# The first loads of a graph attention kernel: W_lin's three blocks on ScalarE's queue, the x tiles alone on SyncE's, one more idle product on TensorE

## The chip, the cores and the metric

The kernel runs on one Trainium2 chip, on all eight cores of it, each with its own eighth of the batches (8 of 64). The cores don't talk to each other. The time is the device time in microseconds of the slowest core. All sizes below are for one core.

## What is computed

`reference` takes x (64 x 128 x 384), a 0/1 matrix adj (64 x 128 x 128) and the weights of two layers:

```python
h = maximum(layernorm(x), 0)
for l in range(2):
    m_left, m_right = h @ W_left[l].T, h @ W_right[l].T
    u_left, u_right = h @ m_left.T / temper, h @ m_right.T / temper
    u = u_left * adj_tri + u_left * diag_mask + u_right * adj_tri.T
    e = exp(u) * adj
    attention = e / (sum(e, axis=2) + 1e-10)
    h_lin = h @ W_lin[l].T + b_lin[l]
    h = relu(layer_norm(attention @ h_lin, ln_a[l], ln_b[l]))
return x + h
```

## The kernel before

The eight batches of a core form two groups of four; a layer of a group is a turn, so there are four turns. Each float32 operand of a product is split into a high and a low part (`HI`, `LO`, type float32r), and a product is made in three passes, HI x HI, HI x LO and LO x HI.

The order of work on each engine is written out by hand, one program per engine, and the engines meet only at semaphores. What this case is about is the first tenth of the program, up to the point where TensorE has work without a gap.

- **SyncE** (the SP program, L254 on) issues nearly all loads. Its first ones are four tiles of x of group 0 (`load_x0(b)`, L262, 192 KB each), the three row blocks of layer 0's W_lin (`load_lin0(c)`, L270, 192 KB each, tile `w_raw`), then W_left and W_right of layer 0 (`load_raw`, L258, 576 KB each), then the x tiles of group 1 and the rest. Each has its own semaphore. The order is x 0, x 1, lin 0, lin 1, x 2, lin 2, x 3.
- **ScalarE** (the ACT program) starts with `touch_root` (L645), an activation on one column that brings in the table of the square root. Then come the square roots of the variances of x 0 and x 1 (L638), the high parts of the first two transposed tiles (`x_turn`, L623), and the high part of lin 1 (L619).
- **VectorE** (the DVE program) takes the statistics of x 0 and of x 1 (L865, L869) before it normalises x 0 (reciprocal L873, L885) and then x 1. Next it casts lin 0 (`first_linear_high(0)`, L858) and makes the low parts of the transposed tiles (L892). Then it takes the statistics of x 2, casts lin 2 (L858), and only after that normalises x 2.
- **GpSimd** makes the low parts of the three W_lin blocks (L1272).
- **TensorE** (the PE program) first runs `warm(WARM)`, ten products of a tile of zeros whose result nobody reads (L316). Then it transposes x 0 and x 1 (`x_turn`, L324), runs the first 12 products of `first_linears` (L424), which need lin 0 and lin 1, and transposes x 2 (L324). After that it has the products with lin 2, the transposes of x 3, the other linears, the projections (L374), and so on.

The semaphore that SyncE waits for before it reuses a third of `w_raw` (`lin0_lo`) stands well behind these loads.

Of the kernel before, what the change touches and what calls it, by code (L numbers as in the profile page):

```python
# [5 lines left out]
def adj_gnn_kernel(nc, x, adj, adj_turned, W_left, W_right, W_lin_turned, b_lin, ln_a, ln_b, out):  # L6
# [9 lines left out]
    GROUP = 4  # L16
# [4 lines left out]
    CH = H // 128  # L21
# [4 lines left out]
    INV_TEMPER = 1.0 / float(H) ** 0.5  # L26
    DDOF = (H / (H - 1.0)) ** 0.5
    EPS_LN, EPS_IN, EPS_SUM = 1e-3, 1e-5, 1e-10
    WARM = 10
    HI, LO = 0, 1  # L30

    PASSES = ((HI, HI), (HI, LO), (LO, HI))
# [20 lines left out]
    with ctx:  # L53
        def sb(name, shape, dt=f32):
            return ctx.enter_context(nc.sbuf_tensor(name, shape, dt))
# [4 lines left out]
        def sems(name, n):  # L60
            return [sem(f"{name}{i}") for i in range(n)]


        w_raw = sb("w_raw", [128, RAWS, CH, H])
# [97 lines left out]
        lin0_loaded = sems("lin0_loaded", CH)  # L162
# [88 lines left out]
        def half_columns(half):  # L251
            return slice(half * H // 2, (half + 1) * H // 2)

        @block.sync  # L254
        def _(sp):
            def load_raw(n):
                layer, m = WEIGHTS[n]
                sp.dma_start(w_raw[:, n % RAWS], (W_left, W_right, W_lin_turned)[m][layer].rearrange(  # L258
                    "(c p) h -> p c h", p=128)).then_inc(raw_loaded[n], 16)

            def load_x0(b):
                sp.dma_start(x_in[0][:, b, :], x_g[0][:, b]).then_inc(x0_loaded[b], 16)  # L262

            def load_adj(g):
                sp.dma_start(adjT[:, g], adjT_g[g]).then_inc(adj_loaded[g], 16)
                sp.dma_start(adj_in[:, g], adj_g[g]).then_inc(adj_loaded[g], 16)


            def load_lin0(c):
                sp.dma_start(w_raw[:, 0, c], W_lin_turned[0][c * 128:(c + 1) * 128, :]).then_inc(lin0_loaded[c], 16)  # L270

            load_x0(0)
            load_x0(1)
            load_lin0(0)
            load_lin0(1)
            load_x0(2)
            load_lin0(2)
            load_x0(3)
            load_raw(1)
            load_raw(2)  # L280
            for b in range(GROUP):
                sp.dma_start(x_in[1][:, b, :], x_g[1][:, b]).then_inc(x1_loaded[b], 16)
                if b == 1:
                    sp.dma_start(bias_row[:, 0], b_lin[0:1, :].to_broadcast([128, H])).then_inc(bias_loaded, 16)
            load_adj(0)
            with nc.allow_non_contiguous_dma("a few hundred words, once"):
                sp.dma_start(a_col[:, :], ln_a[0].rearrange("(c p) -> p c", p=128)).then_inc(vec_loaded, 16)
                sp.dma_start(b_col[:, :], ln_b[0].rearrange("(c p) -> p c", p=128)).then_inc(vec_loaded, 16)
            for c in range(CH):
                sp.wait_ge(lin0_lo[c], 1)  # L290
            load_raw(RAWS)
            load_adj(1)
            sp.dma_start(bias_row[:, 1], b_lin[1:2, :].to_broadcast([128, H])).then_inc(row_loaded, 16)
            sp.dma_start(a_row[:, :], ln_a[1:2, :].to_broadcast([128, H])).then_inc(row_loaded, 16)
            sp.dma_start(b_row[:, :], ln_b[1:2, :].to_broadcast([128, H])).then_inc(row_loaded, 16)
            for n in range(RAWS + 1, len(WEIGHTS)):
                sp.wait_ge(weight_lo[n - RAWS], 1)
                load_raw(n)
            for done, count, g, first, end in OUT_PARTS:
                sp.wait_ge(done, count)  # L300
                if (g, first) == (1, 0):
                    sp.wait_ge(out_done_pool, 1)
                sp.dma_start(out_g[g][:, first:end], z[g][:, first:end, :]).then_inc(out_stored, 16)
            for half in range(2):
                own = half_columns(half)
                sp.wait_ge(out_done, 4 + half)
                sp.dma_start(out_g[1][:, GROUP - 1, own], z[1][:, GROUP - 1, own]).then_inc(out_stored, 16)
            sp.wait_ge(out_stored, 16 * STORES)

        @block.tensor  # L310
        def _(pe):
            def warm(products):

                pe.wait_ge(warm_ready, 1)
                for _ in range(products):
                    pe.matmul(bank[:, 3, 0:128], warm_tile[:, :], warm_tile[:, :], start=True, stop=True)  # L316
# [230 lines left out]

            warm(WARM)
            pe.wait_ge(const_ready, 1)
# [55 lines left out]
        def _(act):  # L605
# [30 lines left out]
            def x_square_root(g, first, end):  # L636
                act.wait_ge(x_moments, GROUP * g + end)
                act.activation(x_root[:, g, first:end], x_mv[:, g, first:end, 1], ACT.Sqrt,  # L638
                               bias=eps_col[:, 0:1]).then_inc(x_rooted, 1)
# [5 lines left out]
            def touch_root():  # L645

                act.wait_ge(eps_ready, 1)
                act.activation(table_touch[:, 1:2], eps_col[:, 0:1], ACT.Sqrt).then_inc(root_set, 1)
# [66 lines left out]
            def rectify(t, b, parts):  # L715
# [3 lines left out]
                for part in range(parts):  # L719
                    own = slice(part * H // parts, (part + 1) * H // parts)  # L720
                    act.activation(z[g][:, b, own], z[g][:, b, own], ACT.Relu).then_inc(out_rectified, 1)

            touch_root()
            x_square_root(0, 0, 1)
            x_square_root(0, 1, 2)
# [620 lines left out]
```

## Time and profile before

| | |
|---|---|
| time, median of 3 runs | 123.81 us (123.19 to 124.26) |
| span of the profiled execution, slowest core (core 5) | 121.6 us |
| spans of the eight cores | 120.4 to 121.6 us |
| moved by the DMA engines on core 5 | 8.63 MB, mean 71 GB/s |

The profile is of one execution, its spans taken from the first to the last instruction of a core. The median of the unprofiled runs lies 2.2 us above the span. TensorE's share is the largest. A row of the chain of waits or of the timeline begins with its start and its length in microseconds from the start of the core's span.

### The profile page before, as it was taken

Reading aid. Unit: us, or ns where it says so; the run is one execution under the profiler, and the core shown is the slowest. Engines: PE = TensorE matmul, PEld = TensorE weight load, DVE = VectorE, ACT = ScalarE, POOL = GpSimd, SP = SyncE. Lnnn points to the kernel's source line nnn. Section 1 sums busy time; section 2 is a strip of 40 time slices with the busy share of each in tenths; the row PEclk is TensorE's granted clock in tenths of the full one; section 3 lists DMA queues with packets and bytes.
Section 4 is the critical chain, followed back from the end, with each engine's and each line's share of the span. In section 5 each row is a group of like instructions: output and inputs, shape, how many; then the busy total and the mean of one; then the engine's idle time right before and its main releaser. Section 6 shows DMA issues by size and latency. Waiting matters only on the chain.

```text
span 121.6 us, 1895 instructions; the slowest of 8 cores (120.4 to 121.6 us)
## 1 busy us (share of the span) xinstructions
PE 113.3 (93%) x675; PEld 102.8 (84%) x675; DVE 93.3 (77%) x224; ACT 62.6 (51%) x132; POOL 12.7 (10%) x31
## 2 busy tenths in 40 slices
PE   6887999999999999999999999999999999999910
PEld 6856888878988888999988888999999999999700
DVE  0676587999976668776699989664977989778882
ACT  4142448495946515665454649636465414544650
POOL 6045000000000020000000030000002200022071
PEclk9999999999999999999999999999999999999995
DMA  3999967987810000000000000000000030300303
GB/s 99 149 262 263 341 175 162 280 122 135 258 49 3 5 0 0 0 0 0 0 5 0 0 0 0 0 0 5 0 0 3 0 129 5 129 0 0 129 0 129
DMA packets 8472, 8.63 MB, mean 71 GB/s; under 512 B 1296, under 2 KB 8464, under 8 KB 8464
## 3 DMA queue, kind: packets, MB, share of 16 engines
q1 hardware_dynamic: 8176, 8.33, 26.7%
q10 hardware_dynamic: 288, 0.20, 0.5%
q8 instruction: 5, 0.08, 0.3%
q14 instruction: 3, 0.02, 0.1%
HBM read 6.95 MB, written 1.57 MB: 70 GB/s over the span
## 4 chain that ended last, share of the span: by engine, by line
PE 85%; DMA 6%; DVE 2%; SPq 2%; issue 1%; POOL 1%; ACT 0%; DVEq 0%; ACTq 0%
PE bank L374 41%; PE bank L416 17%; PE bank L474 14%; PE bank L544 7%; DMA w_raw<-_L_gnn_W_lin_turned_dram 6%; PE bank L424 2%; PE bank L341 2%; PE bank L324 2%; SPq L262 1%; SPq L270 1%; DVE bank L1048 1%; POOL c_root L1278 0%; DVE bank L1037 0%; DVE z L885 0%; DVE w L858 0%
## 5 line engine op out<-in xcount | busy, mean ns | idle before, releaser
L374 PE MATMUL bank<-hT,w 128*128 128x512 f32 (+1 forms) x270 | 53.4, 350 | 0.0
L374 PEld LDWEIGHTS bank<-hT,w 128*128 128x128 f32 x270 | 43.3, 188 | 6.3
L669 ACT ACTIVATE nT<-bank 128x512 fp32r<-128x512 f32 (+1 forms) x30 | 15.2, 511 | 15.9 <-PE bank L374 15.8
L416 PE MATMUL bank<-w,hT 128*128 128x384 f32 x117 | 22.4, 340 | 0.0
L906 DVE TENSOR_TENSOR nT<-bank,nT 128x512 fp32r<-128x512 f32 (+1 forms) x30 | 17.2, 578 | 4.6 <-ACT nT L669 4.1
L416 PEld LDWEIGHTS bank<-w,hT 128*128 128x128 f32 x117 | 19.9, 188 | 0.2 <-ACT hT L623 0.2
L474 PE MATMUL bank<-nT,hT 128*128 128x256 f32 x144 | 18.5, 284 | 0.0
L474 PEld LDWEIGHTS bank<-nT,hT 128*128 128x128 f32 x144 | 18.0, 191 | 0.0
L675 ACT ACTIVATE h_lin<-lin_full 128x384 fp32r<-128x384 f32 x15 | 7.8, 525 | 8.4 <-DVE lin_full L912 8.2
L544 PE MATMUL bank<-h_lin,expT 128*128 128x386 f32 (+1 forms) x48 | 10.2, 342 | 0.2 <-ACT h_lin L680 0.2
L912 DVE TENSOR_TENSOR lin_full<-bank,bias_row 128x384 f32<-128x384 f32 x15 | 8.2, 550 | 1.9 <-PE bank L416 1.9
L544 PEld LDWEIGHTS bank<-h_lin,expT 128*128 128x128 f32 x48 | 8.4, 188 | 1.0 <-issue 0.4
L702 ACT ACTIVATE e_full<-u_sum 128x256 f32<-128x256 f32 (+1 forms) x9 | 3.5, 393 | 10.7 <-DVE u_sum L949 10.7
L917 DVE TENSOR_TENSOR h_lin<-lin_full,h_lin 128x384 fp32r<-128x384 f32 x15 | 8.1, 550 | 1.1 <-ACT h_lin L675 1.1
L1282 POOL TENSOR_TENSOR c_std<-c_mv,half_pow 128x4 f32<-128x4 f32 x2 | 2.0, 1022 | 57.3 <-DVE c_mv L992 57.3
L1278 POOL TENSOR_TENSOR c_root<-c_square,half_pow 128x2 f32<-128x2 f32 (+1 forms) x5 | 3.2, 641 | 37.3 <-ACT hT_full L689 37.3
L865 DVE BATCH_NORM_STATS2 x_bn<-x_in 128x6 f32<-128x384 f32 x8 | 4.4, 549 | 3.2 <-DMA x_in<-in_x_dram 3.2
L424 PE MATMUL bank<-w,hT 128*128 128x384 f32 x27 | 6.0, 355 | 0.5 <-ACT w L619 0.3
L967 DVE TENSOR_TENSOR expT<-em_full,expT 128x256 fp32r<-128x256 f32 (+1 forms) x9 | 3.6, 395 | 3.0 <-ACT expT L708 2.8
L900 DVE TENSOR_TENSOR hT<-hT_full,hT 128x512 fp32r<-128x512 f32 x6 | 4.1, 686 | 2.2 <-ACT hT_full L663 2.2
L832 DVE TENSOR_TENSOR w<-w_raw,w 128x1152 fp32r<-128x1152 f32 x4 | 5.4, 1351 | 0.5 <-ACT w L615 0.5
L316 PE MATMUL bank<-warm_tile 128*128 128x128 f32 x20 | 4.6, 429 | 1.1 <-DVE warm_tile L1070 1.1
(87 smaller groups left out, 123.0 us busy)
## 6 DMA issues: line engine op xcount, KB each, us to landing
x_in<-in_x_dram SPq DMA_DIRECT2D x8, 192.0 KB, 8.1
w_raw<-in_L_gnn_W_left_dram SPq DMA_DIRECT2D x2, 576.0 KB, 8.8
w_raw<-in_L_gnn_W_right_dram SPq DMA_DIRECT2D x2, 576.0 KB, 10.6
out_dram<-z SPq DMA_DIRECT2D x3, 384.0 KB, 2.5
w_raw<-_L_gnn_W_lin_turned_dram SPq DMA_DIRECT2D x3, 192.0 KB, 5.8
w_raw<-_L_gnn_W_lin_turned_dram SPq DMA_DIRECT2D x1, 576.0 KB, 12.3
adjT<-in_adj_turned_dram SPq DMA_DIRECT2D x2, 256.0 KB, 6.8
adj_in<-in_adj_dram SPq DMA_DIRECT2D x2, 256.0 KB, 8.6
```

What stands on the lines that cost most here:

```text
L316: pe.matmul(bank[:, 3, 0:128], warm_tile[:, :], warm_tile[:, :], start=True, stop=True)
L374: mm = pe.matmul(project_bank(k, first, end), w[ws][:, layer, m, o, c * 128:(c + 1) * 128], hT[g][hs][:, o, first * S:end * S], start=(i = ...
L416: mm = pe.matmul(linear_bank(t, b)[:, 0:H], hT[g][hs][:, c, b * S:(b + 1) * S], w[ws][:, layer, LIN, c, :], start=(i == 0 and not own_bias ...
L424: return pe.matmul(linear_bank(0, b)[:, 0:H], hT[0][hs][:, c, b * S:(b + 1) * S], w[ws][:, 0, LIN, c, :], start=start, stop=stop)
L474: mm = pe.matmul(score_bank(t, u)[:, (b - first) * 2 * S:(b - first + 1) * 2 * S], hT[group_of(t)][hs][:, c, b * S:(b + 1) * S], nT[ns][:, ...
L544: mm = pe.matmul(context_bank(t, b)[:, 0:wide], expT[es][:, b, :], h_lin[ls][:, b, 0:wide], start=(i == 0), stop=(i == 2))
L669: act.activation(nT[HI][:, c, first:end, m, :], project_bank(k, first, end).rearrange("p (b i) -> p b i", i=S), ACT.Copy).then_inc(project ...
L675: act.activation(h_lin[HI][:, b, 0:H], lin_full[:, b, :], ACT.Copy).then_inc(linear_hi, 1)
L832: dve.tensor_tensor(w[LO][:, layer, m], w_raw[:, n % RAWS], w[HI][:, layer, m].bitcast(f32), ALU.subtract).then_inc(weight_lo[n], 1)
L906: dve.tensor_tensor(nT[LO][:, c, first:end, m, :], project_bank(k, first, end).rearrange("p (b i) -> p b i", i=S), nT[HI][:, c, first:end, ...
L912: dve.tensor_tensor(lin_full[:, b, :], linear_bank(t, b)[:, 0:H], bias_row[:, layer_of(t), :], ALU.add).then_inc(linear_full, 1)
L917: dve.tensor_tensor(h_lin[LO][:, b, 0:H], lin_full[:, b, :], h_lin[HI][:, b, 0:H].bitcast(f32), ALU.subtract).then_inc(linear_lo, 1)
```

## The change

`WARM` goes from 10 to 11. SyncE now issues the four x tiles one after the other and goes straight on to W_left and W_right. The three blocks of W_lin are issued by ScalarE, in front of `touch_root`. Nothing that is computed changes, and no engine gets another wait.

```diff
-    WARM = 10
+    WARM = 11
...
-            def load_lin0(c):
-                sp.dma_start(w_raw[:, 0, c], W_lin_turned[0][c * 128:(c + 1) * 128, :]).then_inc(lin0_loaded[c], 16)
-
-            load_x0(0)
-            load_x0(1)
-            load_lin0(0)
-            load_lin0(1)
-            load_x0(2)
-            load_lin0(2)
-            load_x0(3)
+            for b in range(GROUP):
+                load_x0(b)
             load_raw(1)
             load_raw(2)
...
+            for c in range(CH):
+                act.dma_start(w_raw[:, 0, c], W_lin_turned[0][c * 128:(c + 1) * 128, :]).then_inc(lin0_loaded[c], 16)
             touch_root()
             x_square_root(0, 0, 1)
```

On SyncE, the start of the program, the difference between before (-) and now (+); `w_raw` from `W_lin_turned` are the W_lin blocks, `w_raw` from `W_left` and `W_right` the next two weights:

```order
-L262 DMA x_in0<-in_x_dram 128x384 x2
-L270 DMA w_raw<-in_L0_gnn_W_lin_turned_dram 128x384 x2
-L262 DMA x_in0<-in_x_dram 128x384
-L270 DMA w_raw<-in_L0_gnn_W_lin_turned_dram 128x384
-L262 DMA x_in0<-in_x_dram 128x384
+L262 DMA x_in0<-in_x_dram 128x384 x4
 L258 DMA w_raw<-in_L0_gnn_W_left_dram 128x3x384
 L258 DMA w_raw<-in_L0_gnn_W_right_dram 128x3x384
```

Three transfers have left the queue: x 2 is now the third of it instead of the fifth, and W_left the fifth instead of the eighth.

On ScalarE, the start of the program before, with what each row waits for:

```order
L648 ACT_TABLE_LOAD
L648 ACTIVATE table_touch<-eps_col 128x1 [waits eps_ready]
L638 ACTIVATE x_root<-x_mv,eps_col 128x1 [waits x_moments] x2
L623 ACTIVATE hT<-bank 128x3x128 [waits xturn_mm] x2
L619 ACTIVATE w<-w_raw 128x384 [waits lin0_loaded1]
```

The same place now:

```order
L715 DMA w_raw<-in_L_gnn_W_lin_turned_dram 128x384 x3
L639 ACT_TABLE_LOAD
L639 ACTIVATE table_touch<-eps_col 128x1 [waits eps_ready]
L629 ACTIVATE x_root<-x_mv,eps_col 128x1 [waits x_moments] x2
L614 ACTIVATE hT<-bank 128x3x128 [waits xturn_mm] x2
L610 ACTIVATE w<-w_raw 128x384 [waits lin0_loaded1]
```

Three issues without a wait stand ahead of the table load; the rest of the program keeps its order.

## Rows read from the trace of the kernel before

**Rows 1.** Page, busy time of each engine over the span.

```profile
PE 113.3 (93%) x675; PEld 102.8 (84%) x675; DVE 93.3 (77%) x224; ACT 62.6 (51%) x132; POOL 12.7 (10%) x31
```

**Rows 2.** Timeline of core 5, TensorE: start us, length us, line, tile, count, idle before.

```profile
1.12 4.64 PE L316 MATMUL bank<-warm_tile 128*128 128x128 f32 x20 [1.12 <-DVE warm_tile L1070]
6.09 1.04 PE L324 MATMUL bank<-ident,z 128*128 128x128 f32 x6 [0.33 <-DVE z L885]
8.62 1.83 PE L424 MATMUL bank<-w,hT 128*128 128x384 f32 x9 [0.29 <-ACT w L619]
11.15 0.55 PE L324 MATMUL bank<-ident,z 128*128 128x128 f32 x3 [0.70 <-DVE z L885]
```

**Rows 3.** Chain that ended last, core 5: start us, length us, what.

```profile
3.13 7.00 DMA w_raw<-_L_gnn_W_lin_turned_dram
...
10.15 0.36 DVE w L858
```

**Rows 4.** Spans and mean granted clock of the cores.

```profile
core 2: 121.3 us, clock 0.994
core 3: 120.4 us, clock 0.989
core 4: 120.7 us, clock 0.985
core 5: 121.6 us, clock 0.987
```

**Rows 5.** Chains up to 12 us of core 2 (first row) and core 3 (the others).

```profile
10.85 0.55 PE bank L324 x3
...
3.13 5.76 DMA w_raw<-_L_gnn_W_lin_turned_dram
...
9.92 0.55 PE bank L324 x3
```

**Rows 6.** Chain up to 12 us of core 4.

```profile
1.25 3.47 DMA x_in<-in_x_dram
...
6.22 0.53 PE bank L324 x3
...
10.16 0.55 PE bank L324 x3
```

**Rows 7.** DMA issues of core 5 at 1.3, 1.8 and 2.3 us: size, us to landing.

```profile
x_in<-in_x_dram SPq DMA_DIRECT2D x1, 192.0 KB, 3.3
w_raw<-_L_gnn_W_lin_turned_dram SPq DMA_DIRECT2D x1, 192.0 KB, 5.0
w_raw<-_L_gnn_W_lin_turned_dram SPq DMA_DIRECT2D x1, 192.0 KB, 5.8
```

**Rows 8.** The same at 1.8 us on core 4.

```profile
w_raw<-_L_gnn_W_lin_turned_dram SPq DMA_DIRECT2D x1, 192.0 KB, 3.5
```

**Rows 9.** Timelines of core 5, SyncE's and ScalarE's issues and ScalarE's first work.

```profile
0.81 0.86 SPq L262 DMA_DIRECT2D x_in<-in_x_dram  x2
...
1.71 0.42 SPq L270 DMA_DIRECT2D w_raw<-_L_gnn_W_lin_turned_dram  x1
...
5.08 2.10 SPq L282 DMA_DIRECT2D x_in<-in_x_dram  x2
...
118.46 0.90 ACTq L818 DMA_DIRECT2D out_dram<-z  x2
...
2.10 0.20 ACT L648 ACTIVATE table_touch<-eps_col 128x1 f32<-128x1 f32 x1
4.58 0.30 ACT L638 ACTIVATE x_root<-x_mv,eps_col 128x1 f32<-128x1 f32 x1 [2.28 <-DVE x_mv L869]
```

**Rows 10.** Core 5 by stage: PE, PEld, DVE, ACT, POOL busy, PEclk, DMA share, GB/s.

```profile
2.00:3.00 1.00, 1.00 (x7) 1.00 (x7) 0.00 (x0) 0.29 (x2) 0.70 (x4) 1.00 0.83 272
...
5.00:6.00 1.00, 0.76 (x4) 0.46 (x3) 0.93 (x5) 0.30 (x1) 0.00 (x0) 1.00 0.81 118
```

**Rows 11.** TensorE's groups up to 8 us on core 2, forms apart: busy us, mean ns.

```profile
L324 PE MATMUL bank<-ident,z 128*128 128x128 f32 x6 | 1.5, 416 | 0.1
```

## Prediction

> **What bounds the kernel now.** I read the page first. TensorE is busy for 113.3 of 121.6 us [rows 1], so the question is where the rest lies. The timeline of TensorE gives it: after the ten idle products there is a start with small gaps, and the last gap ahead of the long solid stretch ends at 11.15 us on core 5, where x 2 is transposed [rows 2]. From there TensorE's pieces follow each other in the chain up to the tail. I then compared the cores, because this gives a ruler. Span less start of that transpose is 121.6 - 11.15 = 110.45 on core 5, 121.3 - 10.85 = 110.45 on core 2, 120.7 - 10.16 = 110.54 on core 4 and 120.4 - 9.92 = 110.48 on core 3 [rows 2, 4 to 6]. So whatever moves the transpose of x 2 (call its start T) moves the end by as much, and nothing between 12 and 122 us has to be touched. The kernel's time is that of the slowest core, so T of the slowest core counts: 11.15 us.
>
> What sets T differs from core to core, and this is the heart of the case.
>
> - On cores 5, 2 and 3 the chain goes back to lin 2. On core 5 it is issued at 3.13 us and lands 7.00 us later, at 10.13; the cast of it starts at 10.15 [rows 3], and 1.00 us later TensorE transposes x 2, since VectorE casts lin 2 before it normalises x 2. On core 3 the landing takes 5.76 us, and T is 9.92 [rows 5].
> - On core 4 it goes back to x 1. It lands at 1.25 + 3.47 = 4.72 us, the first transpose at 6.22 and that of x 2 at 10.16 [rows 6]. The way from x 1's landing to the first transpose is therefore 1.50 us, and from there to T it is 3.94 us, together 5.44 us. It is so long because VectorE works in order: x 0 is not normalised before the statistics of x 1 are taken.
>
> So T = max(landing of x 1 + 5.44, landing of lin 2 + 1.02), and on the slowest core, with x 1, the second issue, at 0.81 + 0.43 + 3.3 = 4.54 us [rows 7, 9], it is max(9.98, 11.15). Lin 2 binds, and x 1 has 1.17 us of slack.
>
> **The change, part by part.**
>
> SyncE: three issues fewer ahead of W_left. One takes 0.43 us (0.86 us for two) [rows 9], so x 2 and x 3 are issued 0.9 and 1.3 us earlier. The transfers are not held up by issuing, though: the 16 DMA engines are already busy 0.83 of the time between 2 and 3 us and stay at 0.81 between 5 and 6 [rows 10]. The issue time gives nothing by itself; what counts is the order in which the engines take the tiles.
>
> ScalarE: three issues ahead of the table load. The nearest rows are 0.45 us each (0.90 us for two on this queue at the end) and, as the upper bound, 1.05 us (2.10 us for two issues on a full SyncE queue) [rows 9]. The touch of the table ended at 2.30 us and the first square root starts at 4.58, after 2.28 us of idling. I take 3 x 0.45 = 1.35 us, because both queues are empty at that time; the touch then ends at 3.65 and 0.93 us of cover is left. Cost 0. With the upper bound, 3.15 us, the touch would end at 5.45 and the square root of x 0 would be 0.87 us late. The slack of x 1 on the slowest core (1.17 us) would still take it.
>
> TensorE: one more idle product is two of the 20 rows, 2 x 4.64 / 20 = 0.46 us [rows 2]. The last one would end at 6.22 instead of 5.76 us, where the first transpose starts at 6.09. If the transposes come no later than now, this costs 0.13 us at most at a place with 1.17 us of slack; if they come later, nothing. Cost 0. It costs its full 0.46 us only on a core where x 1's path decides and x 1 isn't late.
>
> The order of the tiles. Before, one queue held x 0, x 1, lin 0, lin 1, x 2, lin 2, x 3. Now there are two, x 0, x 1, x 2, x 3 and lin 0, lin 1, lin 2. If the engines take from both in turn, the order is x 0, lin 0, x 1, lin 1, x 2, lin 2, x 3: x 1 and lin 0 have changed places, and lin 2 is the sixth of seven as it was. So x 1 lands later. Lower bound: its present 4.54 us. Upper bound, if it takes the place of lin 0: 1.71 + 5.0 = 6.71 us on core 5, but 1.71 + 3.5 = 5.21 us on core 4 [rows 7 to 9]. These are far apart, as the pace of the loads falls from 272 GB/s between 2 and 3 us to 118 GB/s between 5 and 6 [rows 10], at the time when lin 0 is under way. At the first pace three tiles of 0.197 MB would be there 2.2 us after the start at about 2, plus the time that the last engine is behind. I take 5.4 us, nearer to core 4. T by x 1 is then 5.4 + 5.44 = 10.84 us.
>
> Lin 2 is issued at about 0.8 + 2 x 0.45 = 1.7 us instead of 3.13. As it is sixth either way, it can't gain all of that; but nothing of SyncE's queue lies ahead of it once its turn has come. The bounds are no gain (10.13 us) and 1.4 us. I take 0.3 us, 9.83 us, near the lower one because the transfers are the limit: T by lin 2 is 10.85 us.
>
> The two are level. T falls from 11.15 to about 10.85 us on the slowest core, the profile's time from 121.6 to 121.3 us, and, made against the median, 123.81 - 0.30 = 123.5 us. Since x 1 may now bind on any of the eight cores and the slowest counts, I add 0.2 us of the spread between them: 123.7 us.
>
> Here a rule speaks against the change. The Trainium skill ("DMA: Bandwidth & Descriptors", section "Issuing engines are not separate DMA queues") says that transfers started from different engines run on the same 16 DMA engines and interleave, and that issuing from several saves only issue time. Rows 10 agree that the engines are shared and busy. By the rule alone the sum would be 0, 123.8 us.
>
> **The rivals.**
>
> *x 1 comes late, and the kernel is slower* (place: x 1's statistics on VectorE). For it: lin 0 took until 6.71 us on core 5, and if the slow stretch belongs to the reading of W_lin itself, it now falls in front of x 1. The point from which it decides is a landing of x 1 after 11.15 - 5.44 = 5.71 us on the slowest core. With x 1 at lin 0's 6.71 us T is 12.15, 1.0 us more: 124.8 us. With x 1 as late as lin 1 today (issued 0.47 us after lin 0, 2.18 + 5.8 = 7.98 us [rows 7]) T is 13.4: 126.1 us. Against it: core 4, 5.21 us. The same page of the Trainium skill (section "Queues, rings and completion order") says that an engine goes round its queues packet by packet; that is the interleaved order assumed above.
>
> *x 1 keeps its place and lin 2 comes early, and the kernel is faster.* If ScalarE's queue starts a bit later than SyncE's, x 0 and x 1 land as now, T by x 1 is 9.98 us, and a lin 2 at core 3's time (3.13 + 5.76 = 8.89 us [rows 5]) gives 9.91. The slowest core then does what core 3 does: T falls by 1.2 us, 122.6 us.
>
> *The clock rises late.* The six transposes of x 0 and x 1 took 1.04 us on core 5 and 1.5 us on core 2, 416 ns each [rows 2, 11], although they are the same work: on core 2 TensorE still ran at 1.2 GHz, on core 5 at 2.4. The granted clock of a 1 us stretch reads 1.00 for either. If x 1 is late, TensorE idles longer after the warm-up. A core that has not risen by then would run the transposes (0.46 us more) and perhaps the 12 products behind them at half speed, 12 x 0.20 = 2.4 us more at the pace of nine in 1.83 us [rows 2]. Less the slack of 1.17 us that is between nothing and 1.7 us; I take 1.2, 125.0 us. Against it: the added product covers 0.46 us of the idling.
>
> *The change does nothing.* If lin 2 lands at its old time and x 1 before 5.71 us, the result is 123.8 us, inside the forecast's own range.
>
> **How the numbers follow.** About 1% (1.24 us) is what a measurement of this kernel can tell from no change. Forecast, T within 0.8 us of the old one, with no change included: 0.53, 123.7 us, its own range 123.0 to 124.5. The faster rival: 0.20, centred on 122.6, so 0.12 is over 1% faster. The slower rival: 0.22, 124.8 to 126.1, of which 0.19 is over 1% slower. The clock: 0.05, of which 0.03 is. Faster 0.12, slower 0.19 + 0.03 = 0.22, within 1% the remaining 0.66. The range goes from 122.5 to 125.3 us; it leaves out the far end of the slower rival (0.13) and the near tail of the faster one (0.06).
>
> **What would show it.** In the profile of the changed kernel: x 1's statistics (L865) start at about 5.4 us, the first transposes at about 6.9, lin 2 is cast at about 9.8 and x 2 transposed at 10.85 on the slowest core; span less T stays 110.5 us. ScalarE's three issues take about 1.35 us and the first square root waits for VectorE, not for the table. The prediction is wrong if x 1 lands after 6 us or before 4.7, if the square root ends its wait at the table load, or if the time from T to the end is no longer 110.5 us.

## The result, and the profile after

The changed kernel takes 126.3 us (126.16 to 126.63, four runs) against 123.57 us before on the same chip, 2.2% more: ratio 1.0224, 95% interval 1.0178 to 1.0271. The forecast was 123.7 us with a range up to 125.3. Here and below, a ratio leaves out the executions in which the chip was in a slower state, and a median counts them.

The page of the changed kernel (core 4), busy time and clock (the clock row gives tenths of full speed in 40 slices of 3.1 us):

```profile
span 124.4 us, 1899 instructions; the slowest of 8 cores (122.7 to 124.4 us)
PE 114.7 (92%) x677; PEld 104.9 (84%) x677; DVE 93.3 (75%) x224; ACT 62.5 (50%) x132; POOL 12.7 (10%) x31
PEclk9965799999999999999999999999999999999998
```

The span is 2.8 us longer. VectorE and ScalarE work as long as before, TensorE 1.4 us longer [rows 1], and its clock has a dip between about 6 and 16 us. The same row of the kernel before shows none:

```profile
PEclk9999999999999999999999999999999999999995
```

The timeline of TensorE on core 7, one of the two slowest (124.4 us), answers to [rows 2]:

```profile
1.11 5.06 PE L307 MATMUL bank<-warm_tile 128*128 128x128 f32 x22 [1.11 <-DVE warm_tile L1063]
8.24 1.52 PE L315 MATMUL bank<-ident,z 128*128 128x128 f32 x6 [2.07 <-DVE z L878]
9.79 4.34 PE L415 MATMUL bank<-w,hT 128*128 128x384 f32 x12
13.97 0.49 PE L315 MATMUL bank<-ident,z 128*128 128x128 f32 x3
```

x 2 is transposed at 13.97 us, where it was 11.15 on the slowest core before. From there to the end it is 124.4 - 13.97 = 110.4 us; on the eight cores this is 110.4 to 110.7. The whole loss lies in the first 14 us. It has two parts, and the chain of the same core shows where the first comes from:

```profile
1.23 5.50 DMA x_in<-in_x_dram
...
6.76 0.57 DVE x_bn L858
...
7.62 0.49 DVE z L878
...
8.24 1.52 PE bank L315 x6
...
9.79 4.34 PE bank L415 x12
```

x 1, issued at 1.23 us, now takes 5.50 us and lands at 6.73. Before, it took 3.3 [rows 7], and lin 2 was what the chain went back to [rows 3]. The issues of core 7 at 1.3 us, and lin 2 at 1.8 us (the columns are those of [rows 7]):

```profile
x_in<-in_x_dram SPq DMA_DIRECT2D x1, 192.0 KB, 5.5
w_raw<-_L_gnn_W_lin_turned_dram ACTq DMA_DIRECT2D x1, 192.0 KB, 5.9
...
w_raw<-_L_gnn_W_lin_turned_dram ACTq DMA_DIRECT2D x1, 192.0 KB, 7.4
```

Lin 2 lands at about 1.7 + 7.4 = 9.1 us (8.6 to 9.4 on the eight cores, 8.9 to 10.1 before), and nobody waits for it any more.

The second part is the clock. On core 4 (also 124.4 us), whose path was the same in both kernels, core by stage: PE, PEld, DVE, ACT, POOL busy, granted clock, DMA share, GB/s:

```profile
6.00:8.00 2.00, 0.07 (x1) 0.10 (x2) 1.45 (x6) 0.58 (x2) 0.00 (x0) 0.85 1.02 280
8.00:10.00 2.00, 1.97 (x7) 1.30 (x7) 1.20 (x3) 1.02 (x3) 1.00 (x1) 0.50 0.98 220
10.00:12.00 2.00, 2.00 (x7) 1.98 (x7) 1.93 (x6) 0.67 (x2) 1.01 (x1) 0.50 0.91 274
12.00:14.00 2.00, 2.00 (x8) 1.90 (x8) 0.93 (x3) 0.00 (x0) 1.00 (x1) 0.50 1.04 362
```

The timeline of TensorE on the same core:

```profile
1.12 4.08 PE L307 MATMUL bank<-warm_tile 128*128 128x128 f32 x22 [1.12 <-DVE warm_tile L1063]
7.93 1.51 PE L315 MATMUL bank<-ident,z 128*128 128x128 f32 x6 [2.73 <-DVE z L878]
9.47 4.44 PE L415 MATMUL bank<-w,hT 128*128 128x384 f32 x12
13.70 0.75 PE L315 MATMUL bank<-ident,z 128*128 128x128 f32 x3
```

TensorE idles for 2.73 us between the idle products and the first transposes. Its granted clock is 1.00 up to 6 us and 0.50 from 8 to 14, so it falls from 2.4 to 1.2 GHz at about the end of that gap. At that clock the transposes take 1.51 us (1.04 on this core before) and a product 547 ns on average (357 before). From the first transposes to that of x 2 it takes 5.77 us where it took 3.94 [rows 6]. For this core the sum is plain: x 1 at 6.42 instead of 4.72 us gives 1.70 us, the clock 1.83, together 3.53, and the transpose of x 2 moved from 10.16 to 13.70 us. For core 7 the formula of the prediction gives 6.73 + 5.44 = 12.17 us, 1.02 us more than 11.15; the other 1.80 us fall between the first transposes and that of x 2 (5.73 us instead of 3.94). The run with more idle products below shows that this is the clock too, although the granted clock of core 7 reads 1.00 there. On all eight cores the 12 products took 3.34 to 4.44 us.

### The profile page after: what moved, and what is told of

It is laid out like the page before. It is cut to its first block, busy times and chain, and to the rows that moved or that the text cites. A ratio compares the mean times of both kernels' runs of the same rounds, so it can differ in the third digit from the quotient of the medians.

```text
span 124.4 us, 1899 instructions; the slowest of 8 cores (122.7 to 124.4 us)
## 1 busy us (share of the span) xinstructions
PE 114.7 (92%) x677; PEld 104.9 (84%) x677; DVE 93.3 (75%) x224; ACT 62.5 (50%) x132; POOL 12.7 (10%) x31
## 4 chain that ended last, share of the span: by engine, by line
PE 88%; DMA 4%; DVE 3%; issue 1%; POOL 1%; SPq 0%; ACT 0%; DVEq 0%; ACTq 0%
PE bank L365 41%; PE bank L407 16%; PE bank L465 14%; PE bank L535 6%; PE bank L415 6%; DMA x_in<-in_x_dram 4%; PE bank L315 3%; PE bank L332 2%; DVE bank L1041 1%; DVE x_bn L858 0%; POOL c_root L1271 0%; DVE bank L1030 0%; DVE z L878 0%; SPq L262 0%; DVE z L1059 0%
## 5 line engine op out<-in xcount | busy, mean ns | idle before, releaser
L407 PE MATMUL bank<-w,hT 128*128 128x384 f32 x117 | 22.4, 340 | 0.0
L407 PEld LDWEIGHTS bank<-w,hT 128*128 128x128 f32 x117 | 19.9, 188 | 0.2 <-ACT hT L614 0.2
L415 PE MATMUL bank<-w,hT 128*128 128x384 f32 x27 | 7.6, 438 | 0.0
L315 PE MATMUL bank<-ident,z 128*128 128x128 f32 x24 | 4.8, 327 | 2.7 <-DVE z L878 2.7
L415 PEld LDWEIGHTS bank<-w,hT 128*128 128x128 f32 x27 | 6.2, 251 | 0.8 <-issue 0.4
L315 PEld LDWEIGHTS bank<-ident,z 128*128 128x128 f32 x24 | 3.6, 169 | 3.7 <-issue 2.9
L885 DVE SCALAR_TENSOR_TENSOR hT<-bank,hT 128x384 fp32r<-128x384 f32 x8 | 4.4, 555 | 2.0 <-ACT hT L614 1.9
```

The source lines that it names most:

```text
L315: mm = pe.transpose(x_turn_bank(g, b)[:, c * 128:(c + 1) * 128], z[g][:, b, c * 128:(c + 1) * 128], ident[:, :])
L407: mm = pe.matmul(linear_bank(t, b)[:, 0:H], hT[g][hs][:, c, b * S:(b + 1) * S], w[ws][:, layer, LIN, c, :], start=(i == 0 and not own_bias ...
L415: return pe.matmul(linear_bank(0, b)[:, 0:H], hT[0][hs][:, c, b * S:(b + 1) * S], w[ws][:, 0, LIN, c, :], start=start, stop=stop)
```

## The experiments

The ratios are to the kernel before on the same chip, in the same session. Its median was 122.8 to 123.0 us there, 0.6 to 0.7 us below the 123.57 us of the main comparison, which rests on four executions. So sizes that are differences of ratios from different sessions are rough.

**The clock's share.** The changed kernel with more idle products, so that TensorE does not idle before the transposes.

```diff
-    WARM = 11
+    WARM = 18
```

> The changed kernel with 18 idle products instead of 11, nothing else. Theory: x 1 lands at 5.8 to 7.1 us as in the changed kernel, and the 12 products of L415 took 3.3 to 4.4 us there only because TensorE's clock fell to 1.2 GHz after it had idled; with the gap filled they take 2.7 to 2.9 us, the transpose of x 2 starts 3.9 to 4.1 us after the first transposes (5.7 us on the slowest core now), at about 12.3 us, and the time is about 124.8 us. Rival (the length is from late operands, not from the clock): the stretch stays 5 us or longer and the time stays at 126.3 us.

Measured: 124.53 us, ratio 1.0134 (1.0117 to 1.0151). The slowest core, 122.8 us, timeline of TensorE:

```profile
8.38 1.04 PE L315 MATMUL bank<-ident,z 128*128 128x128 f32 x6 [0.20 <-DVE z L878]
9.57 2.67 PE L415 MATMUL bank<-w,hT 128*128 128x384 f32 x12
12.33 0.55 PE L315 MATMUL bank<-ident,z 128*128 128x128 f32 x3
```

The transposes start about as late as in the changed kernel (7.3 to 8.4 us on the eight cores, 7.3 to 8.6 there), but the way from there to x 2's is 3.95 us again, and the 12 products take 2.67 to 2.69 us on all eight cores. So they were long because of the clock. By the ratios, filling the gap buys back 1.0224 - 1.0134 = 0.9% of the time, about 1.1 us; by the medians it is 126.3 - 124.53 = 1.8 us, and by the slowest spans 124.4 - 122.8 = 1.6 us. What is left against the kernel before, 1.3% or 1.6 us, is x 1. The expectation (124.8 us, x 2 at about 12.3 us) held.

**Order or second queue?** SyncE alone, in the order that two queues taken in turn would give; ScalarE issues nothing. (11 idle products.)

```diff
             load_x0(0)
-            load_x0(1)
             load_lin0(0)
+            load_x0(1)
             load_lin0(1)
             load_x0(2)
             load_lin0(2)
             load_x0(3)
```

> SyncE issues all seven tiles alone, in the order x 0, lin 0, x 1, lin 1, x 2, lin 2, x 3 that two queues taken in turn would give, with 11 idle products; ScalarE issues none. Theory (the order does it): x 1 lands at 5.5 to 7 us, the clock falls in the gap, and the time is 126 us or near it. Rival (it is the second queue, which also made x 0 land at 4.0 to 5.2 us instead of 3.2 to 3.7): x 0 lands as before, x 1 by about 5 us, and the time is 124 us or less.

Measured: 125.79 us, ratio 1.0241 (1.0216 to 1.0267). One swap of two loads in a single queue costs as much as the whole change (the added idle product costs nothing, see below). On core 1, the slowest (124.3 us), the timeline of VectorE:

```profile
6.23 0.56 DVE L865 BATCH_NORM_STATS2 x_bn<-x_in 128x6 f32<-128x384 f32 x1 [1.98 <-DMA x_in<-in_x_dram]
```

and that of TensorE:

```profile
7.71 1.51 PE L324 MATMUL bank<-ident,z 128*128 128x128 f32 x6 [2.53 <-DVE z L885]
9.26 4.43 PE L424 MATMUL bank<-w,hT 128*128 128x384 f32 x12
```

And the issues at 1.3 and 1.8 us, the second tile (lin 0) and the third (x 1):

```profile
w_raw<-_L_gnn_W_lin_turned_dram SPq DMA_DIRECT2D x1, 192.0 KB, 2.8
...
x_in<-in_x_dram SPq DMA_DIRECT2D x1, 192.0 KB, 4.5
```

The rival (the second queue) is out. So is another reading, mine of [rows 10]: that the slow stretch belongs to W_lin. As the second tile lin 0 takes 2.8 us (2.8 to 3.1 on the eight cores). The slow tile is the third one, here x 1 (4.2 to 4.9 us).

**Which tiles come first.** Two queues again, but ScalarE's starts with x 1.

```diff
-            for b in range(GROUP):
-                load_x0(b)
+            load_x0(0)
+            sp.dma_start(w_raw[:, 0, 0], W_lin_turned[0][0:128, :]).then_inc(lin0_loaded[0], 16)
+            load_x0(2)
+            load_x0(3)
...
-            for c in range(CH):
+            act.dma_start(x_in[0][:, 1, :], x_g[0][:, 1]).then_inc(x0_loaded[1], 16)
+            for c in range(1, CH):
                 act.dma_start(w_raw[:, 0, c], W_lin_turned[0][c * 128:(c + 1) * 128, :]).then_inc(lin0_loaded[c], 16)
```

> Two queues again, but the second starts with x 1: SyncE issues x 0, lin 0, x 2, x 3 and ScalarE x 1, lin 1, lin 2, ahead of the table load; 11 idle products. Theory (what matters is which tiles are the first two): x 0 and x 1 both land by 4.7 us, lin 0 becomes the late third, and the time is 122.5 to 123.8 us. Rival (the second queue itself makes its tiles late): x 1 lands after 5.3 us, time above 124.5 us.

Measured: 123.41 us, ratio 1.0028 (1.0000 to 1.0057). The issues at 0.8 us and at 1.3 us on core 2:

```profile
x_in<-in_x_dram SPq DMA_DIRECT2D x1, 192.0 KB, 3.7
x_in<-in_x_dram ACTq DMA_DIRECT2D x1, 192.0 KB, 3.9
...
w_raw<-_L_gnn_W_lin_turned_dram SPq DMA_DIRECT2D x1, 192.0 KB, 5.4
w_raw<-_L_gnn_W_lin_turned_dram ACTq DMA_DIRECT2D x1, 192.0 KB, 6.0
```

With x 0 and x 1 at the head of the queues nearly all of the loss is gone. What counts is which two tiles are first, and not how many queues there are. A second queue brings nothing: on the eight cores x 0 takes 2.7 to 3.7 us here, against 2.5 to 3.3 us with one queue in the run before this.

**ScalarE's issues later.** First only behind the touch of the table:

```diff
+            touch_root()
             for c in range(CH):
                 act.dma_start(w_raw[:, 0, c], W_lin_turned[0][c * 128:(c + 1) * 128, :]).then_inc(lin0_loaded[c], 16)
-            touch_root()
```

> The changed kernel with ScalarE's three issues behind the touch of the square root's table, so they start at about 2.3 us instead of 0.8. Theory (W_lin's tiles get in front of x 1): x 0 and x 1 are issued by 1.7 us and go first, x 1 lands by about 4.6 us, the first transposes start at about 6.1 us; lin 0 is issued 0.6 us later than in the kernel before, so the time is 123.3 to 124.3 us. Rival (the place of the issues does not matter, the two queues share the engines evenly either way): x 1 still lands after 5.5 us and the time stays above 125.5 us.

Measured: 125.77 us, ratio 1.0256 (1.0207 to 1.0306). It did not test what it was meant to, because the issues did not move to 2.3 us. ScalarE on core 2:

```profile
0.81 1.28 ACT L639 ACT_TABLE_LOAD   x1 [0.81 <-PEq L1325]
0.94 1.35 ACTq L716 DMA_DIRECT2D w_raw<-_L_gnn_W_lin_turned_dram  x3
2.10 0.20 ACT L639 ACTIVATE table_touch<-eps_col 128x1 f32<-128x1 f32 x1
```

The queue of ScalarE issues while its table loads. The eight cores of this run differ, though, and they tell the same story. On cores 3 and 7 x 1 had landed by 5.2 us, the 12 products took 2.7 us and the spans are 121.1 and 121.0 us, as before the change. On the other six it landed between 5.6 and 7.1 us, the products took 3.7 to 4.4 us and the spans are 122.5 to 123.9 us. Here is TensorE on core 7:

```profile
6.58 1.04 PE L315 MATMUL bank<-ident,z 128*128 128x128 f32 x6 [0.40 <-DVE z L878]
7.77 2.67 PE L415 MATMUL bank<-w,hT 128*128 128x384 f32 x12 [0.15 <-ACT hT L614]
```

To test when the issues go out I held them back with a wait (this runs in place of the edit above):

```diff
+            touch_root()
+            act.wait_ge(const_base, 7)
             for c in range(CH):
                 act.dma_start(w_raw[:, 0, c], W_lin_turned[0][c * 128:(c + 1) * 128, :]).then_inc(lin0_loaded[c], 16)
-            touch_root()
```

> The changed kernel with ScalarE's three issues held back, behind the touch and a wait for GpSimd's constants, which were made at 2.3 us; 11 idle products. This is what the run with the table first was meant to be (there the issues still went out at 0.94 us, beside the table load). Theory (W_lin's tiles push x 1 back because they are issued ahead of or with it): x 1 lands by 4.8 us again, the first transposes start at about 6.2 us, the clock does not fall, and the time is 122.7 to 123.9 us. Rival (two queues are slow whatever the order): x 1 lands after 5.5 us and the time is above 125 us.

Measured: 127.24 us, ratio 1.0366 (1.0326 to 1.0407). The first half came true, and the time went the other way. On core 5 (125.2 us) the statistics of x 1 follow those of x 0 at once, and the transposes start at 5.96 us. But now lin 0 is late: issued at 2.14, it lands 6.1 us later, at about 8.2 us, and TensorE stops behind the transposes.

```profile
4.47 0.53 DVE L859 BATCH_NORM_STATS2 x_bn<-x_in 128x6 f32<-128x384 f32 x1
...
5.96 1.01 PE L315 MATMUL bank<-ident,z 128*128 128x128 f32 x6
8.67 1.00 PE L415 MATMUL bank<-w,hT 128*128 128x384 f32 x3 [1.70 <-DVE w L852]
10.53 3.25 PE L415 MATMUL bank<-w,hT 128*128 128x384 f32 x9 [0.86 <-ACT w L610]
```

My expectation of 122.7 to 123.9 us left out that lin 0 then stands behind x 2, the new third tile. Both tiles are urgent; the theory of x 1 holds, the price of lin 0 was missing from it. The clock has a part again: on the two slowest cores, 0 and 5, the nine products took 3.25 us at a granted clock of 0.50 (10 to 14 us on core 5), against 1.83 us on core 2 (124.2 us).

**The loads behind.** Is x 1 late because W_left and the rest of SyncE's loads take their share?

```diff
+            sp.wait_ge(x0_loaded[3], 16)
             load_raw(1)
```

> The changed kernel with W_left, W_right and all later loads of SyncE held back until x 3 has landed. The whole gets slower, as the weights come late; only the landing of x 1 is of interest. Theory (x 1 is late because of its place, third or fourth, among the first tiles): it still lands at 5.7 to 7.1 us. Rival (the 1.2 MB behind it take its share of the DMA engines): it lands by 5.2 us.

Measured in one execution: spans of 122.4 to 124.4 us. The chain of core 1, the slowest:

```profile
1.24 5.16 DMA x_in<-in_x_dram
```

x 1 lands at 6.40 us with nothing behind the seven tiles. On the eight cores it is 5.4 to 6.7 us (5.75 to 7.10 in the changed kernel). One core lies under the expected 5.7, and none reaches the rival's "by 5.2". So the bulk behind is not what makes x 1 late; with one execution of each, a share of 0.3 us of it can't be excluded. Holding W_left back changed little else: the time of this execution was 126.15 us.

**A pause.** The kernel before, with lin 0 and all behind it issued when x 1 has landed.

```diff
             load_x0(1)
+            sp.wait_ge(x0_loaded[1], 16)
             load_lin0(0)
```

> The kernel before, in which SyncE issues lin 0 and all behind it only when x 1 has landed (about 4.5 us). The whole gets slower, as every later load is late; only how long the third tile takes is of interest. If the slow stretch comes with the third tile whenever it is read, lin 0 takes 3.5 us or more from its issue. If it is bound to the time from 3.5 to 5.5 us after the start, or to the pile of loads behind, lin 0 takes 2.9 us or less, as x 0 did.

Measured in one execution: 125.53 us. The issues of core 4 at 3.8, 4.3 and 4.8 us, which are lin 0, lin 1 and x 2:

```profile
w_raw<-_L_gnn_W_lin_turned_dram SPq DMA_DIRECT2D x1, 192.0 KB, 2.3
w_raw<-_L_gnn_W_lin_turned_dram SPq DMA_DIRECT2D x1, 192.0 KB, 2.6
x_in<-in_x_dram SPq DMA_DIRECT2D x1, 192.0 KB, 4.1
```

On the eight cores lin 0 takes 2.3 to 2.5 us, lin 1 2.4 to 3.5 and x 2 3.6 to 4.9. The third tile of the program is fast when a pause stands ahead of it, and again it is the third after the pause that takes long. So neither "the third tile whenever it is read" nor "the time from 3.5 to 5.5 us" describes it: lin 0 was fast, but x 2 became slow. Two tiles of a burst are quick, the next one is not. Why, no run here shows.

**The idle product.** Undone in the changed kernel, and added alone to the kernel before:

```diff
-    WARM = 11
+    WARM = 10
```

> The changed kernel with 10 idle products as before, so the loads' part of the change alone. Theory (the new order of the loads makes both the late x 1 and the falling clock): the time stays at 126.0 to 126.6 us, since TensorE idles 0.1 to 0.45 us longer ahead of transposes that start at the same time. Rival (the added product carries part of the loss): 0.3 us or more faster than the changed kernel, 125.9 us or less.

```diff
-    WARM = 10
+    WARM = 11
```

> The kernel before with 11 idle products instead of 10. Theory: on the slowest core the path through lin 2 has 1.1 us of slack there, so the product costs nothing there and up to 0.45 us on cores where x 1 decides: 123.6 to 123.9 us. Rival (the added product itself delays TensorE): 124.0 us or more on all cores, the first transposes 0.4 us later.

Measured: 126.37 us, ratio 1.0277 (1.0239 to 1.0316), and 122.87 us, ratio 1.0005 (0.9991 to 1.0018). In the changed kernel it makes no difference that the intervals can tell; in the kernel before it costs nothing. (The second expectation named 123.6 to 123.9 us; the kernel before itself ran at 122.84 us in that session.) All of the 2.2% is the order of the loads and what follows from it.

**A faster start?** In the kernel before, VectorE casts lin 2 before it normalises x 2. Turned round:

```diff
-            first_linear_high(2)
             x_reciprocal(0, 2, 3, 3)
             x_normalise(2)
+            first_linear_high(2)
```

> The kernel before (one queue, 10 idle products) in which VectorE normalises x 2 ahead of its cast of lin 2. Theory (on the slowest cores the transpose of x 2 waits for lin 2 only because the cast stands in front of the normalisation): x 2 lands 0.5 to 1.5 us ahead of lin 2, so the transpose starts at 10.6 us at the latest instead of 11.15 and the time falls by 0.2 to 0.6 us, ratio 0.995 to 0.998. Rival (the products behind the transpose need lin 2 anyway, so the wait only moves): ratio 0.999 to 1.002.

> The two queues that start with x 0 and x 1 (lin 0 behind x 0, lin 1 and lin 2 behind x 1), 11 idle products, and VectorE normalises x 2 ahead of its cast of lin 2. Theory (the same as for one queue; lin 2 and x 2 land at about the same time here, 8.2 to 9.4 us, which is all the start needs): ratio to the kernel before 0.997 to 1.001. Rival (the later start of both x tiles with two queues, 0.3 us, decides): 1.002 to 1.005.

Measured: with one queue and 10 idle products 122.82 us, ratio 0.9977 (0.9954 to 1.0000); with the two queues that start with x 0 and x 1 and 11 idle products 123.15 us, ratio 1.0013 (0.9995 to 1.0030). The first is at the edge of what can be told: 0.3 us by the ratio, 0.1 us by the medians, and the interval reaches from 0.6 us to nothing. The second lies between its theory (up to 1.001) and its rival (from 1.002) and decides nothing. In the first, the chain of the slowest core (121.0 us) goes back to x 2 and no longer to lin 2:

```profile
2.65 5.66 DMA x_in<-in_x_dram
...
10.21 0.55 PE bank L324 x3
```

## Why the prediction was wrong

Two terms failed, both ahead of x 2's transpose: the landing of x 1, taken too early, and the clock, priced as a rare case of its own. The other terms held or did not bind.

- **The ruler held.** Start of x 2's transpose to the end of the span: 110.4 to 110.7 us on all eight cores. The prediction had 110.45 to 110.54 on four cores of the kernel before; on all eight it is 110.45 to 110.7.
- **The formula for T held, as long as the clock is up.** With x 1 at 6.42 us core 4's transposes start at 7.93, 1.51 us later (1.50 in the formula); with the clock kept up (18 idle products) the rest is 3.95 us (3.94).
- **The three issues on ScalarE** took 1.38 us for all (forecast 1.35), the touch ended at 3.70 (forecast 3.65), and the first square root waited for VectorE, 1.15 us on core 7. Cost 0, as said.
- **The idle product** cost nothing, as said.
- **Lin 2** landed at 8.62 to 9.44 us on the eight cores (8.9 to 10.13 before) and did not bind. On the slowest core it was forecast at 9.83, level with x 1.
- **The step that failed first** is the landing of x 1. The prediction took "5.4 us, nearer to core 4" between 4.54 and 6.71. It was 5.75 to 7.10 us on the eight cores. The order of arrival was right (on core 7 x 0 at 4.0 us, lin 0 at 4.2, x 1 at 6.7, lin 1 at 7.2), and for x 1 the rival's numbers were the right ones: "With x 1 at lin 0's 6.71 us T is 12.15". The kernel's time is that of the slowest core, and for that the upper bound of the slowest core should have been taken, not one of a quick core. The rows to see it were there, since a third tile took 5.0 us on core 5. The pace that the term was worked out from, three tiles at the first 272 GB/s, did not last to the third tile (see the last section). I had weighed whether this was a property of W_lin; the run with the two loads swapped shows that it goes with the place.
- **The step that failed second** is that the clock was priced as a case of its own, with a chance of 0.05, and not as what a late x 1 brings with it. The same 1.2 us and more of waiting that make x 1 decide also leave TensorE idle, 1.4 to 2.8 us on the eight cores in place of 0 to 1.05. The clock was low on all eight for a part of the 12 products at least: on core 4 it fell in the gap; on core 3 after the transposes; on core 7 transposes and products were both slow, and the trace doesn't tell whether it had ever risen before them. The two terms belong in one rival: 1.0 + 1.8 us more in the profile, which is near the 2.7 us that the medians show. The prediction's "between nothing and 1.7 us" took the slack of 1.17 us off the clock, but a late x 1 has used up that slack already. Before the slack its bound was 0.46 + 2.4 = 2.9 us, and 1.8 us were measured.
- **The rule cited against the change** (the Trainium skill, "DMA: Bandwidth & Descriptors", section "Issuing engines are not separate DMA queues") names the gain that isn't there: nothing but issue time is saved. The two-queue run that starts with x 0 and x 1 agrees, ratio 1.0028. What the change really did was to reorder the tiles. The interleaving that the same page of the Trainium skill describes under "Queues, rings and completion order" fits the order in which the tiles landed, with x 1 behind x 0 and lin 0, and the single queue with that order gives the same time (1.0241 against 1.0224).

## What to carry to other kernels

When loads are spread over two queues, write down the order of arrival that results, and give the last one that the first consumer needs its bound from the slowest core. Two small tiles at the head of a queue can be worth 2% of a kernel of 120 us; a second queue by itself was worth nothing here. A late operand can cost more than its lateness when TensorE is left idle by it, so price the clock together with the wait, and cover the gap with idle products if the wait can't be removed (here they gave back 1.1 to 1.8 us).

## What was not expected of the hardware

- After a quiet DMA queue, tiles of 192 KB do not take equally long from issue to landing. On one queue, over the eight cores of the kernel before and of the runs with one queue, the first took 2.3 to 3.3 us, the second 2.4 to 4.0 and the third 3.5 to 5.2, whatever it held (x or W_lin). In the changed kernel, with two queues, the two heads took 3.0 to 4.5 us and x 1 4.5 to 5.9; without the bulk behind them 2.8 to 4.3 and 4.2 to 5.4.
- Between the second and the third tile the flow of data nearly stops. Core 0 of the kernel before, the columns as for core 4 above:

```profile
3.00:3.50 0.50, 0.50 (x4) 0.50 (x4) 0.00 (x0) 0.00 (x0) 0.00 (x0) 1.00 1.66 301
4.00:4.50 0.50, 0.50 (x5) 0.50 (x4) 0.47 (x3) 0.17 (x1) 0.00 (x0) 1.00 0.18 25
5.00:5.50 0.50, 0.29 (x3) 0.10 (x1) 0.46 (x3) 0.28 (x1) 0.00 (x0) 1.00 1.28 215
```

  On every core of that kernel one half microsecond between 3.5 and 5 us stays at or below 80 GB/s, when 0.4 to 0.5 MB have moved. The DMA engines' busy share in it is 0.18 on core 0 and 0.81 on core 5. In the run with the pause the dip comes back 0.4 to 0.5 MB after the pause; with two queues in the changed kernel it comes only after 0.6 to 1.1 MB. The cause is open.
- With two queues x 0 itself came later: 3.0 to 4.4 us from its issue in the changed kernel, 2.4 to 2.9 before. With x 1 at the head of the second queue it was 2.7 to 3.7 us.
- A DMA issue on ScalarE doesn't wait for a table load ahead of it (0.94 us, beside a load from 0.81 to 2.09 us). The other way round the load started only behind the three issues, at 2.21 us in the changed kernel.
- The clock can fall after the work has come back. Core 3 of the changed kernel ran its six transposes in 1.04 us, full speed, and then 12 products in 3.94 us. Core 3 by stage, the columns as for core 4 above:

```profile
6.00:8.00 2.00, 0.74 (x5) 0.56 (x6) 1.86 (x7) 0.48 (x2) 0.00 (x0) 1.00 0.81 181
8.00:10.00 2.00, 1.85 (x7) 1.47 (x6) 1.63 (x4) 1.21 (x3) 1.69 (x2) 0.60 0.98 231
```

- The row of the granted clock is not enough by itself. On core 7 it reads 1.00 in every stretch up to 16 us, while the 12 products took 4.34 us there, as on core 4 at 0.50. The mean length of one form of product is the safer sign.
